# Cross-attention masks loaded as four rows and widened on VectorE, one more context block loaded turned, one block no longer split

### What does this kernel compute?

```python
def xattn(x, context, mask, W_q, W_k, W_v, W_o, b_o):      # x 8x128x512, context 8x2048x384
    q = (x @ W_q).reshape(b, n, 8, 64)
    k = (context @ W_k).reshape(b, j, 8, 64)
    v = (context @ W_v).reshape(b, j, 8, 64)
    sim = einsum('bihd,bjhd->bhij', q, k) * 64 ** -0.5
    sim = where(mask[:, None, None, :], sim, -finfo.max)
    attn = softmax(sim, -1)
    return einsum('bhij,bjhd->bihd', attn, v).reshape(b, n, 512) @ W_o + b_o

x = x + xattn(layernorm(x), ctx_768, mask, ...)
x = x + self_attention(layernorm(x), Wq, Wkv, Wo)          # over the 8 batches
x = x + ternary_ffn(layernorm(x), w_gate, w_up, w_down)    # weights rounded to -1, 0, 1
```

### What does the change do?

Each batch's mask comes as four rows, to partitions 0, 32, 64 and 96, and a VectorE shuffle copies each of them in place to the 32 partitions of its group; GpSimd's bias waits for the shuffle, and the mask tile is first cleared once by GpSimd. Both first masks are issued ahead of context block 1; the masks of batches 2 to 7 are issued where they were, after steps 3, 7, 11 and so on, and their shuffles stand behind the masked scores of steps 5, 9, 13 and so on. Block 14 becomes a loaded block: by the program's rule its context then comes at step 15, and steps 11 to 17 are all loaded. Block 16 leaves the list of split blocks.

```diff
@@ sems
-        (ident_in_done, mask_first, const_in, x_in, ...
+        (ident_in_done, const_in, x_in, ...
...
+        (dve_step, mask_wide, consts, ...
...
-        LOADED = sorted(list(range(3, STEPS, 2)) + [8, 12, 16, 22, 26, 30])
+        LOADED = sorted(list(range(3, STEPS, 2)) + [8, 12, 14, 16, 22, 26, 30])
...
-        SPLIT = [2, 4, 6, 8, 10, 12, 14, 16, 18, 20, 22, 29, 30]
+        SPLIT = [2, 4, 6, 8, 10, 12, 14, 18, 20, 22, 29, 30]
...
@@ block.sync
             def load_mask(b):
                 if b >= 2:
                     sp.wait_ge(bias_done, NQ * (b - 1))
-                sp.dma_start(mask_s[:, b % 2, :], mask[b]).then_inc(mask_in[b % 2], 16)
+                sp.dma_start(mask_s[0:P:32, b % 2, :], mask[b]).then_inc(mask_in[b % 2], 16)
...
             load_ctx(0)
-            sp.dma_start(mask_s[:, 0, 0:QK], mask[0, :, 0:QK]).then_inc(mask_first, 16)
+            sp.wait_ge(pool_const, 3)
+            load_mask(0)
+            load_mask(1)
             load_ctx(1)
             load_ctx(2)
-            sp.dma_start(mask_s[:, 0, QK:S], mask[0, :, QK:S]).then_inc(mask_in[0], 16)
             load_turned(LOADED[0])
...
             load_turned(LOADED[2])
-            load_mask(1)
             for s in range(STEPS + 1):
...
                 if s % NQ == 3 and 1 < s // NQ + 2 < B:
                     load_mask(s // NQ + 2)
@@ block.gpsimd
+            nc.gpsimd.memset(mask_s[:].rearrange("p b s -> p (b s)").bitcast(F32), 0.0).then_inc(pool_const, 1)
...
             def mask_bias(n):
                 b, q = quarter(n)
-                if n:
-                    pool.wait_ge(mask_in[b % 2], 16 * (b // 2) + 16)
-                else:
-                    pool.wait_ge(mask_first, 16)
+                pool.wait_ge(mask_wide, b + 1)
@@ block.vector
+            def widen_mask(b):
+                dve.wait_ge(mask_in[b % 2], 16 * (b // 2) + 16)
+                words = mask_s[:, b % 2, :].bitcast(mybir.dt.uint32)
+                nc.vector.stream_shuffle(words, words, [0] * 32).then_inc(mask_wide, 1)
+
+            widen_mask(0)
+            widen_mask(1)
...
                 if s - 4 in SPLIT:
                     context_low(s - 4)
+                if s % NQ == 1 and 1 < s // NQ + 1 < B:
+                    widen_mask(s // NQ + 1)
@@ kernel (host)
-        "mask": laid(np.broadcast_to(mask[:, None, :], (B, P, S))),
+        "mask": laid(np.broadcast_to(mask[:, None, :], (B, P // 32, S))),
```

More of the change, by code:

```diff
@@ L170, in sems @@
             return [es.enter_context(nc.semaphore(n)) for n in names.split()]
-        (ident_in_done, mask_first, const_in, x_in, bo_in, wv_in, wo_in, wq2_in, wk2_in, wv2_in, wo2_in, y_out) = sems(
-            "ident_in_done mask_first const_in x_in bo_in wv_in wo_in wq2_in wk2_in wv2_in wo2_in y_out")
+        (ident_in_done, const_in, x_in, bo_in, wv_in, wo_in, wq2_in, wk2_in, wv2_in, wo2_in, y_out) = sems(
+            "ident_in_done const_in x_in bo_in wv_in wo_in wq2_in wk2_in wv2_in wo2_in y_out")
         ctx_in = sems(" ".join(f"ctx_in{i}" for i in range(SLOTS)))
@@ L190, in perceiver_core @@
             "q2_done v2_act p2_done pT2_act oT2_hi_done xn2T_hi_done wv2_hi_done wo2_hi_done xqT_done sg_done hqT_act")
-        (dve_step, consts, var_done, xn_done, qk_lo_done, ctxT_lo_done, whole_lo_done, ctx_lo_done, pT_lo_done, masked, u_done, u_part, tern_done, mean_done,
+        (dve_step, mask_wide, consts, var_done, xn_done, qk_lo_done, ctxT_lo_done, whole_lo_done, ctx_lo_done, pT_lo_done, masked, u_done, u_part, tern_done, mean_done,
          k2_done, v2_dve, nmax2_done, pn_done, pT2_dve, oT2_lo_done, xn2T_lo_done, xq_done, scales_done, h_done, h_round, y_done) = sems(
-            "dve_step consts var_done xn_done qk_lo_done ctxT_lo_done whole_lo_done ctx_lo_done pT_lo_done masked u_done u_part tern_done mean_done "
+            "dve_step mask_wide consts var_done xn_done qk_lo_done ctxT_lo_done whole_lo_done ctx_lo_done pT_lo_done masked u_done u_part tern_done mean_done "
             "k2_done v2_dve nmax2_done pn_done pT2_dve oT2_lo_done xn2T_lo_done xq_done scales_done h_done h_round y_done")
@@ L1145 @@
     shared = {
-        "ctx": laid(ctx_768), "ctx_t": turned, "mask": laid(np.broadcast_to(mask[:, None, :], (B, P, S))), "wq": slices(L0_xattn_W_q, DK, 1), "wk_t": slices(laid(L0_xattn_W_k).T, 2), "wv": laid(L0_xattn_W_v),
+        "ctx": laid(ctx_768), "ctx_t": turned, "mask": laid(np.broadcast_to(mask[:, None, :], (B, P // 32, S))), "wq": slices(L0_xattn_W_q, DK, 1), "wk_t": slices(laid(L0_xattn_W_k).T, 2), "wv": laid(L0_xattn_W_v),
         "wo": laid(L0_xattn_W_o), "bo": laid(np.broadcast_to(laid(L0_xattn_b_o).reshape(1, D), (P, D))), "wq2": laid(L0_attn_Wq), "wkv2": laid(L0_attn_Wkv),
```

### Where does the old version spend its time?

The page is one execution under the profiler, slowest core; times in us unless marked ns, Lnnn a source line. Parts: engine busy times, 40 slices in busy tenths (PEclk is TensorE's granted clock), DMA queues, the critical chain, the costliest instruction groups (busy, mean ns, idle before and its releaser), DMA issues.

```text
span 269.5 us, 4207 instructions; the slowest of 8 cores (266.5 to 269.5 us)
## 1 busy us (share of the span) xinstructions
PE 260.1 (97%) x1510; PEld 211.6 (79%) x1510; DVE 195.5 (73%) x303; ACT 190.5 (71%) x317; POOL 28.3 (10%) x41
## 2 busy tenths in 40 slices
PE   6998999999999999999999999999999999999985
PEld 6887777897887878878878777767688988889474
DVE  2187877875876779999987748697136586878792
ACT  1474567979869789898898679898557756660422
POOL 1002072030020006006000500000000000001000
PEclk9999999999999999999999999999999868999999
DMA  5999999999999999999999999989999920000001
GB/s 143 307 326 338 301 302 319 338 338 341 338 337 340 319 337 309 302 306 333 269 320 328 342 344 324 364 297 327 336 345 327 312 76 0 0 2 0 2 0 39
DMA packets 17604, 69.58 MB, mean 258 GB/s; under 512 B 1680, under 2 KB 2336, under 8 KB 17584
## 3 DMA queue, kind: packets, MB, share of 16 engines
q1 hardware_dynamic: 17584, 69.32, 78.4%
HBM read 69.05 MB, written 0.26 MB: 257 GB/s over the span
## 4 chain that ended last, share of the span: by engine, by line
PE 69%; DMA 15%; DVE 6%; ACT 3%; SPq 3%; issue 3%; POOL 0%; DVEq 0%; ACTq 0%
PE bank L487 16%; PE bank L564 6%; PE bank L450 6%; PE bank L452 6%; PE bank L451 6%; DMA ctx_raw<-ctx 5%; DMA ctxT_raw<-ctx_t 5%; DMA mlp_raw<-gate_t 5%; PE bank L464 4%; PE bank L394 3%; PE bank L482 2%; PE bank L484 2%; PE bank L483 2%; PE bank L658 2%; PE bank L578 2%
## 5 line engine op out<-in xcount | busy, mean ns | idle before, releaser
L487 PE MATMUL bank<-ctx_raw,pT 128*128 128x384 f32 x152 | 52.3, 487 | 0.3 <-ACT pT L751 0.2
L927 DVE TENSOR_TENSOR ctxT_whole_lo<-ctxT_raw,ctxT_hi 128x1536 fp32r<-128x1536 f32 x21 | 38.0, 1808 | 6.6 <-ACT ctxT_hi L735 6.6
L487 PEld LDWEIGHTS bank<-ctx_raw,pT 128*128 128x128 f32 x152 | 28.3, 189 | 16.9 <-ACT pT L751 0.8
L735 ACT CAST ctxT_hi<-ctxT_raw 128x1536 fp32r<-128x1536 f32 x21 | 31.1, 1479 | 14.0 <-PE bank L452 11.3
L450 PE MATMUL bank<-ctxT_hi,qk_hi 128*128 128x512 f32 x93 | 39.0, 420 | 0.2 <-DVE ctxT_whole_lo L927 0.2
L356 POOL TENSOR_SCALAR bias<-mask_s 128x512 bf16<-128x512 uint8 x32 | 26.0, 837 | 120.0 <-DMA mask_s<-mask 118.7
L452 PE MATMUL bank<-ctxT_hi,qk_lo 128*128 128x512 f32 x93 | 36.5, 392 | 0.0
L980 DVE SCALAR_TENSOR_TENSOR tern<-mlp_raw,half_mean,tern 128x1024 fp8e4<-128x1024 f32 x24 | 30.8, 1324 | 0.9 <-ACT tern L771 0.9
L771 ACT ACTIVATE tern<-mlp_raw,half_mean 128x1024 fp8e4<-128x1024 f32 x24 | 26.3, 1142 | 0.8 <-DVE half_mean L972 0.8
L765 ACT ACTIVATE tern<-mlp_raw 128x1024 fp8e4<-128x1024 f32 x24 | 25.3, 1054 | 1.5 <-DMA mlp_raw<-up_t 1.2
L951 DVE CUSTOM_DVE_ANT_0 probs<-bank,bias,negm 128x512 f32<-128x512 f32 x24 | 17.9, 746 | 10.3 <-PE bank L452 10.3
(11 more groups left out here) (153 smaller groups left out, 457.8 us busy)
## 6 DMA issues: line engine op xcount, KB each, us to landing
ctx_raw<-ctx SPq DMA_DIRECT2D x32, 768.0 KB, 11.8
ctxT_raw<-ctx_t SPq DMA_DIRECT2D x21, 768.0 KB, 9.0
mlp_raw<-gate_t SPq DMA_DIRECT2D x8, 512.0 KB, 11.2
mlp_raw<-up_t SPq DMA_DIRECT2D x8, 512.0 KB, 12.0
mlp_raw<-down_t SPq DMA_DIRECT2D x8, 512.0 KB, 11.3
wq_s<-wq SPq DMA_DIRECT2D x1, 2048.0 KB, 18.4
wk_s<-wkv SPq DMA_DIRECT2D x1, 2048.0 KB, 24.3
wv_s<-wkv SPq DMA_DIRECT2D x1, 2048.0 KB, 19.9
```

The lines of the kernel that those rows point to most:

```text
L487: last = mm(to, pT[:, s % 2, t * P:(t + 1) * P], ctx_raw[:, slot(s), t, :], start=(q == 0 and t == 0), stop=(q == NQ - 1 and t == KT - 1))
L735: cp(ctxT_hi[:, s % 2], ctxT_raw[i % TR][:]).then_inc(whole_hi_done, 1)
L927: tt(ctxT_whole_lo[i % TR][:], ctxT_raw[i % TR][:], f32(ctxT_hi[:, s % 2]), ALU.subtract).then_inc(whole_lo_done, 1)
```

### How long did it take before?

| | |
|---|---|
| time before, median of 3 | 271.34 us (271.17 to 272.15) |
| the profiled execution | 271.31 us, span of its slowest core 269.5 us |
| PE, PEld busy | 260.1 us (97%), 211.6 us (79%) |
| DVE, ACT, POOL busy | 195.5 us (73%), 190.5 us (71%), 28.3 us (10%) |
| read from HBM | 69.05 MB |
| chain that ended last, by engine | PE 69%, DMA 15%, DVE 6%, ACT 3% |

### What was predicted before the run?

The prediction took TensorE to bound the score steps, with transfers almost level. From 271.34 us it took 0.84 us net (1.31 us of transposes saved, 0.47 us returned by unsplit block 16), giving 270.5 us, range 268.9 to 272.3.

### What happened to the run time?

Run time went up by 1.8%.

The kernel after takes 276.45 us (median of 4, 276.20 to 277.25) against 271.75 us for the kernel before beside it: ratio 1.0183, 95% interval 1.0149 to 1.0217. It is slower by 4.7 us, outside the range of 268.9 to 272.3 us.

What follows compares the result with a forecast made beforehand.

Steps and rivals of the forecast that it cites:

- block 14's twelve transposes: On TensorE's chain: block 14 comes turned, so its twelve transposes go, saving 1.31 us.
- eight products of an unsplit block: On TensorE, block 16 no longer splits: its sums take 2.58 us against 2.11 us split, giving back 0.47 us.
- the eight shuffles: On VectorE: estimated 6 us in all, from a 128x512 pass of 746 ns, against some 2 us saved on blocks 14 and 16.
- the smaller masks' gain: Off the path: mask copies shrink from 2.10 to 0.07 MB; with turned block 14, about 3.8 us less transfer, none counted.
- TensorE hardly waits for data: In the score steps: TensorE busy 49.79 and 49.92 of 50 us, so no transfer time was counted on the path.
- The strongest way to the slower side: VectorE's 3 to 4 us mask wait near step 25, with turned loads 11 to 17, stops TensorE some 2.5 us: 273.0 us.
- VectorE's free time: In the two middle stretches: 6 to 11 us free in each, said to take the shuffles' added work.
- A loss of more than 0.5%: Whole kernel: slower by over 0.5%, chance 0.14; within 0.5%, 0.54; faster by over 0.5%, 0.32.

### Why was the prediction wrong?

**What held.** The prices of TensorE's and VectorE's work held: between the loads behind step 11's and step 13's scores the same core gains the 1.30 us of block 14's twelve transposes (core 6: 0.60 us ahead, then 1.90), eight products of an unsplit block are 2.58 us, and the eight shuffles take 742 ns each (I had 746 from a pass of the same shape). The masks were no burden: with block 14 turned by TensorE as before and the rest of the change kept, the kernel took 271.08 against 272.22 us, ratio 0.9957. I had set the smaller masks' gain to zero. Where it arises is not shown: at step 11 the changed kernel is ahead by only 0.26 us on average over its cores.

**The step that failed.** I said that TensorE hardly waits for data, and therefore counted none of the transfers on the path. TensorE's freedom from waits was a result of the order of the loads, with little in reserve: the queue was full (a DMA share of 0.98 to 1.00), and turned block 17, issued at 79.19 us, landed 9.1 us later, 1.0 us before its use. On such a queue a transfer lands when all that is ahead of it has landed. The turned blocks share three buffers, and each is issued by the scores three loaded blocks back. With block 14 in the list, every turned block from 15 to 17 moves one step later in SyncE's order, and plain blocks 12 and 18, 1.57 MB, which are first used behind block 17 (at 96.47 and 102.25 us), go ahead of it. After block 16 was there (84.28 us), block 17 came at 91.82 us: 7.54 us for the 2.36 MB of blocks 12, 18 and 17, or 313 GB/s, close to the 319 to 356 GB/s that the queue moved there.

**The main cause**, then, is block 14's place in the list: turned block 17 is issued three steps ahead of its scores, not four, and behind two plain blocks. It takes 9.7 us to land, about as long as before, but ScalarE is free for it 5.9 us after its issue, where that was 10.1 us before. ScalarE, which works in order, waits 3.83 us for it with the copy that TensorE needs still behind it, TensorE stops for 2.79 us on the slowest core, and on six of eight cores the clock falls. With the turned block 14 added to the kernel before and nothing else, it took 276.69 against 272.22 us, ratio 1.0143. Of the two, the order weighs more: by an estimate from the landings block 17 would have been there at about 86.8 us without the two plain blocks ahead of it (91.8 less the 5.0 us between the landings at 84.3 and 89.3 us), and ScalarE was free at 87.99. Moving only the order, in the kernel before and without one byte more (block 17 issued at 80.07 in place of 79.19 us, but behind those plain blocks), brought the whole loss: 276.57 us, ratio 1.016. Cutting two of the plain blocks to a quarter in the changed kernel took it away: ratio 0.9952. Putting the plain blocks behind again, with the changed kernel's lead, cut the stop at step 16 from 2.79 to 0.67 us. That the way between issue and use is also shorter has a part: ScalarE still waited 2.05 us there, and the kernel took 275.47 against 273.43 us, ratio 1.0075, with a new wait for a mask in it.

The Trainium skill, page "DMA: Bandwidth & Descriptors", section "Queues, rings and completion order", says that on each of the 16 engines descriptors are consumed in ring order. The trace agrees: the two plain blocks issued from 77.43 us on landed 10.0 and 11.4 us after their issue, at about 87.4 and 89.3 us, and block 17, issued behind them at 82.13 us, at 91.8 us.

**The size.** The strongest way to the slower side that I named was VectorE's wait for a mask together with the turned loads of steps 11 to 17 on the full queue, 2.5 us of stop, 273.0 us. Half of it was right. VectorE's wait for the last mask came, 0.2 to 2.7 us on six cores, at the place named, but TensorE was busy in 34.00 of the 34 us about the longest of them: VectorE's free time took it. The turned loads did stop TensorE, and the loss about step 16 of the slowest core is 5.63 us, from 0.93 us ahead (93.15 against 94.08 us, the load that follows step 16's scores) to 4.70 us behind. In the two traces that is 2.79 less 0.21 us of stop, 5.49 less 2.85 us for the sums of block 11, and 0.85 less 0.44 us for the next transposes. So 3.05 us of the 5.63 is the clock, which I had left out. The loss does not need it, though: core 4 kept its clock at 1.00, stopped for 1.64, 1.01 and 1.73 us, and was 4.49 us later at step 17 than before (104.42 against 99.93 us).

A stretch of core 0 after, which also stopped for 2.8 us there but kept its clock, against core 6:

```profile
core 0: us, PE busy (x) PEld busy (x) DVE busy (x) ACT busy (x) POOL busy (x), PEclk, DMA share, GB/s
...
96.00:102.00 6.00, 6.00 (x33) 4.64 (x32) 4.34 (x8) 5.37 (x10) 0.00 (x0) 1.00 1.01 341
```

33 matmuls in 6 us at 1.00 on core 0, 12 at 0.50 on core 6; at step 17 core 0 stands at 102.04 us and core 6 at 105.48. (Their spans, 268.0 and 274.6 us, differ by about as much again behind the cross-attention.) The Trainium skill, page "TensorE: Matmul & The Clock Gate", Part 1, says that the clock has two states and that activity releases the throttle. The trace agrees in the two levels, and with idle matmuls put into the stop the clock stayed at 1.00 on seven of eight cores, where two had kept it without them; how much of the median the clock alone is stays open, since that filler took 4.63 us, the kernel took 277.06 us with it, and the slowest core fell before it.

**The odds.** A loss of more than 0.5% had a chance of 0.14. The rows that spoke for more were in hand: a queue with a share of 0.98 to 1.00, a chain of which transfers were 15%, and a list whose seven consecutive entries leave three buffers only three steps apart instead of four.

### What carries over to other kernels?

When a block joins a list that is loaded through rotating buffers, write out the new order of all the loads on that queue, step by step, before counting what it saves: later members can move back by one place (here three did), and on a full queue whatever slips ahead of one of them is time added to its landing. Compare each load's landing with the moment of its use: that an engine does not wait for data on a full queue is no reserve (here 1.0 us). Ask which transfer is wanted first, and keep long-lead loads behind the urgent ones. Price a stop of a busy TensorE with the time at the lower clock that can follow it.

### What did the runs show of the hardware that was not expected?

The same stop cost different cores different amounts: of the six cores that stopped 2.6 to 3.6 us at the same sums, five fell in clock right after it (0.50 to 0.72 in the stretch from 96 to 102 us) and core 0 did not. Core 3, the sixth that fell, did so ahead of these sums, behind waits of 2.11 and 1.01 us. And core 4 waited 4.4 us in three pieces (1.64, 1.01 and 1.73 us) between 88 and 98 us with its clock at 1.00. GpSimd's bias pass went from a mean of 837 ns to 1059 ns though its work is the same; nothing waited for it.
